# Attention step of a fused vision block: the query/key product in one run behind the shifted scores, and the queries plus maxima ahead of the division

## The chip, the cores and the metric

The kernel runs on one core of one Trainium2 chip. The metric is the device time of the whole program in microseconds, lower is better. Inputs and outputs are fp32 in HBM.

## What is computed

Three layers in a row on 32 images: patches are embedded and joined with 77 text rows (113 rows of 256 per image), then attention with 16 heads of 16, rotary positions and a residual, then a soft mixture of 64 experts with 32 slots each. Only the attention is touched:

```python
h = concatenate([tok(x), txt], axis=1)            # 32 x 113 x 256
n = layernorm(h)
q, k, v = rope(n @ Wq.T), rope(n @ Wk.T), n @ Wv.T # 16 heads of 16
att = softmax(q @ k.T * 16 ** -0.5)                # per image and head, 113 x 113
h = h + (att @ v) @ Wo.T
h = h + ffn(layernorm(h))                          # routed slots, not touched
```

## The kernel before

The program runs in three parts, one behind the other: patch embedding, attention, slots (soft mixture of experts). The attention goes image by image through a software pipeline. Each engine executes the same sequence of steps b = -3 to 31; a step works on several images at once: it normalises image b + 3 (`normalises`), makes the query/key product of image b + 2 (`projects`), turns queries, keys and makes values of image b + 1 (`turns`), does scores and softmax of image b (`scores`), divides and turns back the output of image b - 1 (`finishes`), and projects and adds image b - 2 (`adds`). Steps 5 to 28 are a hardware loop, two steps a turn; the others are written out. Steps 1 to 4 also carry the splitting of `phi`, the slots' weights, on GpSimd and ScalarE.

The order within each engine is written by hand and every engine is an in-order queue; semaphores tie them together. In one step TensorE does: raw scores of image b (`score`, L540); four turns of the previous image's values `ot_sb` into `p_qk` (`turn_values`, L577); turns of the new queries (L555); value product and output projection (L568, `p_row`); the turn of the maxima (L616); turns of the new keys (L555); the first third of the query/key product (L568 into `p_qk`, term 0 of three: high by high parts, two matmuls of 512 columns); the shifted scores (`shifted_score`, L549), which are the queries with the negated row maxima joined in, so that the exponential needs no further subtraction; the other two thirds of the product (four matmuls); the turn back of `on` (L589); the turn of `xn` (L644); and the weighing of the values (L560) behind the exponentials.

VectorE does in the same step: the maxima of the raw scores (L361), the reciprocal and division of the previous image's output `on` (`finish`, L334 and L337), `qmax` = queries plus turned maxima (L371), the residual sum `h_out` (L348), the statistics and `xn` of the layer norm (L378, L380, L383, with GpSimd's L434 and L436 between the last two), the rotary products (L393, L396) and two low parts (L354, L407).

The waits that matter here: `shifted_score` waits for `qmax`; `qmax` waits for the turn of the maxima (`qmax_ps_ok`); `finish` waits for all four turns of the values (`o_ps_ok`); the query/key product writes over `p_qk`, which `finish` reads, so it waits for `on_ok`; the turn of `xn` waits for `xn_ok`; and the turn back of `on` and ScalarE's copies follow those.

Of the kernel before, what the change touches and what calls it, by code (L numbers as in the profile page):

```python
# [24 lines left out]
BATCH, PATCHES, WORDS, C = 32, 36, 77, 256  # L25
# [13 lines left out]
GROUPS = HEADS // GH  # L39
# [27 lines left out]
def val(n):  # L67

    return n if isinstance(n, int) else n.k * n.per + n.rest
# [111 lines left out]
def attend(nc, ctx, lasting, embedded, emb_out, begun, ident_in, first_tile, emb, txt, rope_cos, rope_sin, identity, ident, wqk, wv, wo, phi, slot_bias, phi_parts, h2):  # L181
# [139 lines left out]
    def vector(dve, follow, rest):  # L321
# [9 lines left out]
        def finish(b):  # L331

            dve.wait_ge(o_ps_ok, val(b))
            nc.vector.reciprocal(rz[:], o_ps[:, :, :, DH]).then_inc(rz_ok, 1)  # L334
            dve.wait_ge(rz_ok, val(b))
            wait_for(dve, ont_ps_ok, b - 1)
            nc.vector.tensor_tensor(on[:], o_ps[:, :, :, 0:DH],  # L337
                                    rz[:].unsqueeze(3).broadcast_to([T, GROUPS, GH, DH]),
                                    ALU.mult).then_inc(on_ok, 1)
# [16 lines left out]
        def step(b, half, par, flags):  # L356
            normalises, projects, turns, scores, finishes, adds = flags
            if scores:

                dve.wait_ge(score_ok, val(b + 1))  # L360
                nc.vector.tensor_reduce(maxima[:, :, DH:DH + GROUPS],  # L361
                                        p_score[:, :, 0:GROUPS * T].rearrange("p j (g t) -> p j g t", t=T),
                                        AX_X, ALU.max, negate=True).then_inc(max_ok, 1)
            if finishes:
                finish(b)
            if scores:

                dve.wait_ge(qmax_ps_ok, val(b + 1))
                dve.wait_ge(q_ok, val(b + 1))
                wait_for(dve, shifted_ok, b)  # L370
                nc.vector.tensor_tensor(qmax[:], qt[par][:], p_q[:, 0, 0:T].unsqueeze(1).broadcast_to([128, GROUPS, T]),  # L371
                                        ALU.add).then_inc(qmax_ok, 1)
            if adds:
                add(b, half, par, turns)
            if normalises:

                dve.wait_ge(h_ld[1 - par], val(32 * (half(3) + 1)))
                nc.vector.bn_stats(stats[:], h_in[1 - par][:]).then_inc(stats_ok, 1)  # L378
                dve.drain()
                nc.vector.bn_aggr(mv[:], stats[:]).then_inc(mv_ok, 1)  # L380
                dve.wait_ge(rstd_ok, val(b + 4))
                wait_for(dve, xt_ps_ok, b + 2)
                nc.vector.tensor_scalar(xn[1 - par][:], h_in[1 - par][:], mv[:, 0:1], rstd[:], ALU.subtract,  # L383
                                        ALU.mult).then_inc(xn_ok, 1)
            if isinstance(b, int) and b < 0:
                e_vector(dve, b)
            if projects:

                dve.wait_ge(tables_in, 32)
                dve.wait_ge(qk_ok, val(b + 3))  # L390
                wait_for(dve, stack_ok, 4 * (b + 2))
                qk3 = p_qk[:].rearrange("p (h d) -> p h d", d=DH)
                nc.vector.tensor_tensor(rope_a[:], qk3, cos[:].unsqueeze(1).broadcast_to([T, 2 * HEADS, DH]),  # L393
                                        ALU.mult)
                for e in range(2):
                    last = nc.vector.tensor_tensor(  # L396
                        rope_b[:].rearrange("p h (i e) -> p h i e", e=2)[:, :, :, e],
                        qk3.rearrange("p h (i e) -> p h i e", e=2)[:, :, :, 1 - e],
                        sin[:].rearrange("p (i e) -> p i e", e=2)[:, :, e].unsqueeze(1).broadcast_to(
                            [T, 2 * HEADS, DH // 2]), ALU.mult)  # L400
                last.then_inc(rope_ok, 1)
            if finishes:
                low(b, normalises)
            if normalises:

                dve.wait_ge(xt_hi_ok, val(b + 4))
                nc.vector.tensor_tensor(xt_lo[1 - par][:], xt_ps, xt_hi[1 - par][:].bitcast(F32),  # L407
                                        ALU.subtract).then_inc(xt_lo_ok, 1)
# [124 lines left out]
    def tensor(pe, follow, ahead, rest):  # L533
# [10 lines left out]
        def shifted_score(par):  # L544

            for g in range(GROUPS):
                for j in range(GH):
                    rows = slice(32 * j, 32 * j + DH + GROUPS)
                    last = nc.tensor.matmul(p_score[:, j, g * T:(g + 1) * T], kt[par][rows, g, :], qmax[rows, g, :],  # L549
                                            start=True, stop=True)  # L550
            last.then_inc(shifted_ok, 1)

        def turn_stack(out, par, s, done):
            for g in range(GROUPS):
                last = nc.tensor.transpose(out[:, g, 0:T], stack[par][:, s, GH * g:GH * (g + 1), :], ident[0:T, 0:T])  # L555
            last.then_inc(done, 1)
# [7 lines left out]
        def split_product(out, hi, lo, w_hi, w_lo, terms=range(3)):  # L564
            for n in terms:
                a, w = ((hi, w_hi), (hi, w_lo), (lo, w_hi))[n]
                for k in range(KC):
                    last = nc.tensor.matmul(out, a[:, k, :], w[:, k, :], start=n == 0 and k == 0,  # L568
                                            stop=n == 2 and k == KC - 1)
            return last  # L570

        def turn_values(b, turns):

            pe.wait_ge(ot_ok, val(b))
            pe.wait_ge(rope_ok, val(b + 2) if turns else BATCH)
            for g in range(GROUPS):
                last = nc.tensor.transpose(p_qk[:, 128 * g:128 * g + 128], ot_sb[:, g, :], ident[:, :])  # L577
            last.then_inc(o_ps_ok, 1)

        def project_out(b):  # L580
            pe.wait_ge(ont_lo_ok, val(b - 1))
# [11 lines left out]
        def step(b, half, par, flags):  # L593
# [4 lines left out]
                wait_for(pe, exp_ok, 2 * b)  # L598
                score(par)
            if finishes:  # L600
                turn_values(b, turns)
            if turns:
                pe.wait_ge(stack_ok, val(4 * (b + 2) - 2))
                wait_for(pe, qmax_ok, b)
# [12 lines left out]
            if turns:  # L617
                pe.wait_ge(stack_ok, val(4 * (b + 2)))
                wait_for(pe, ot_ok, b)
                turn_stack(p_k, 1 - par, 1, k_ps_ok)  # L620
            if projects:

                pe.wait_ge(xt_lo_ok, val(b + 3))
                if finishes:
                    pe.wait_ge(on_ok, val(b))
                else:
                    wait_for(pe, rope_ok, b + 2)
                split_product(p_qk[:], xt_hi[par], xt_lo[par], wqk_hi, wqk_lo, (0,))
            if scores:
                pe.wait_ge(qmax_ok, val(b + 1))  # L630
                shifted_score(par)
            if projects:
                split_product(p_qk[:], xt_hi[par], xt_lo[par], wqk_hi, wqk_lo, (1, 2)).then_inc(qk_ok, 1)
            if finishes:
                turn_back(b, turns)
            if isinstance(b, int) and b == BATCH - 1:
# [1045 lines left out]
```

## Time and profile before

| | us |
|---|---|
| median of 3 runs | 952.33 |
| lowest, highest | 952.14, 956.34 |
| profiled execution, own time | 957.78 |
| profiled execution, span | 956.1 |
| TensorE busy | 911.8 (95%) |
| VectorE busy | 725.2 (76%) |
| ScalarE busy | 489.8 (51%) |
| GpSimd busy | 525.9 (55%) |

The profile comes from one execution; its own time holds the span and what lies around it. Busy times are sums over the engine's instructions. TensorE's ends are modelled, so a TensorE that looks busy all the time is not at its peak, and a wait shows best at its weight loads (PEld). The attention's scores run from 36 to about 306 us of the span; the slots' part follows.

### The profile page before, as it was taken

The page shows a single profiled execution, that of the slowest core. Times are in us where ns is not written, and L with a number is a line of the kernel's source. Part 1 is how long each engine was busy: PE and PEld are TensorE (multiplying, and loading weights), DVE is VectorE, ACT ScalarE, POOL GpSimd, SP SyncE. Part 2 cuts the span into 40 slices and gives each one's busy share as a digit, 9 for nine tenths or more (in the row PEclk, how much of TensorE's full clock was granted, in tenths as well). Part 3 has the DMA queues.
Part 4 walks back from the last instruction along what each step waited for, and adds up shares of the span by engine and source line. Part 5 has one row for each costly group of instructions (what it writes and reads, how often), then busy time and mean ns, then how long its engine had stood idle before and what let it go on. Part 6 is the DMA issues. An engine that isn't in the chain of part 4 may idle for free.

```text
span 956.1 us, 21713 instructions
## 1 busy us (share of the span) xinstructions
PE 911.8 (95%) x7668; PEld 750.0 (78%) x7668; DVE 725.2 (76%) x1099; ACT 489.8 (51%) x785; POOL 525.9 (55%) x496
## 2 busy tenths in 40 slices
PE   8989999999999788999999999999999869999997
PEld 7777888888886566788888888888888528888886
DVE  3577787777775887699999999999998834555552
ACT  1255555555553454676676666666664443333331
POOL 1275223333321566699999999999997441100100
PEclk9999999999997889999999999999999979999999
DMA  7501111111110533323223233233257594777660
GB/s 262 187 28 45 44 43 43 43 43 43 42 46 27 114 105 94 118 76 100 71 79 99 66 82 99 62 87 99 62 165 294 188 378 164 231 237 246 222 191 18
DMA packets 99925, 110.98 MB, mean 116 GB/s; under 512 B 12216, under 2 KB 91156, under 8 KB 93860
## 3 DMA queue, kind: packets, MB, share of 16 engines
q1 hardware_dynamic: 97760, 106.23, 36.1%
q0 software_dynamic: 1376, 3.70, 1.0%
q8 instruction: 29, 0.48, 0.2%
q10 hardware_dynamic: 740, 0.41, 0.1%
q14 instruction: 20, 0.16, 0.1%
HBM read 72.06 MB, written 38.21 MB: 115 GB/s over the span
## 4 chain that ended last, share of the span: by engine, by line
PE 86%; DVE 5%; POOL 3%; issue 3%; ACT 2%; DVEq 0%; ACTq 0%; POOLq 0%
PE slots_p_sum L1438 20%; PE slots_logits L1469 16%; PE slots_p_turn L1579 11%; PE slots_p_turn L1587 6%; PE attend_p_qk L568 5%; PE slots_p_turn L1423 5%; PE attend_p_row L568 4%; PE attend_p_score L549 3%; PE attend_p_score L540 3%; PE attend_p_k L560 3%; PE embed_acc L148 3%; PE attend_p_qk L577 2%; PE attend_p_k L555 1%; PE attend_p_q L555 1%; PE slots_logits L1548 1%
## 5 line engine op out<-in xcount | busy, mean ns | idle before, releaser
L1438 PE MATMUL slots_p_sum<-slots_x,slots_disp 128*128 128x256 f32 (+1 forms) x928 | 210.3, 382 | 0.5 <-ACT sums_bias L1261 0.5
L1438 PEld LDWEIGHTS slots_p_sum<-slots_x,slots_disp 128*128 128x128 f32 (+1 forms) x928 | 172.0, 190 | 30.4 <-issue 8.4
L1180 POOL TENSOR_TENSOR slots_comb<-slots_comb,slots_cmax 128x1024 f32<-128x1024 f32 x56 | 108.1, 1949 | 11.4 <-DVE slots_cmax L966 10.0
L1579 PE MATMUL slots_p_turn<-slots_y_parts,slots_hi 128*128 128x512 f32 (+1 forms) x464 | 112.3, 394 | 0.0
L446 POOL TENSOR_TENSOR attend_stack<-attend_rope_a,attend_rope_b 113x128 f32<-113x128 f32 x128 | 54.4, 456 | 88.1 <-DVE attend_rope_b L396 88.1
L1579 PEld LDWEIGHTS slots_p_turn<-slots_y_parts,slots_hi 128*128 128x128 f32 (+1 forms) x464 | 85.0, 188 | 18.7 <-issue 0.8
L1192 POOL TENSOR_TENSOR slots_comb<-slots_comb,slots_csum 128x2048 f32<-128x2048 f32 x27 | 97.7, 3619 | 3.4 <-DVE slots_csum L943 3.4
L1185 POOL TENSOR_TENSOR slots_disp<-slots_disp,slots_dsum 128x2048 f32<-128x2048 f32 x27 | 98.5, 3646 | 0.0
L1227 POOL DMA_DIRECT2D out<-slots_o x29 | 15.9, 548 | 145.4 <-DVE slots_o L1107 145.4
L1469 PE MATMUL slots_logits<-phi_hi,slots_xt_hi 128*128 128x512 f32 x224 | 78.4, 432 | 7.6 <-ACT slots_comb L1291 5.3
L953 DVE TENSOR_TENSOR slots_disp<-slots_logits,slots_dmax 128x512 f32<-128x512 f32 x112 | 77.5, 692 | 4.6
L1276 ACT ACTIVATE slots_comb<-slots_comb 128x1024 f32<-128x1024 f32 x56 | 59.4, 1061 | 35.9 <-POOL slots_comb L1180 35.9
L480 ACT ACTIVATE attend_prob_t<-attend_p_score 113x904 f32<-113x904 f32 x64 | 55.7, 923 | 41.6 <-PE attend_p_score L549 41.6
L1249 ACT ACTIVATE slots_ct<-slots_p_turn 128x512 f32<-128x512 f32 x112 | 62.5, 588 | 25.1 <-PE slots_p_turn L1423 25.1
L361 DVE TENSOR_REDUCE attend_maxima<-attend_p_score 113x16 f32<-113x1808 f32 x32 | 65.3, 2041 | 13.2 <-PE attend_p_score L540 13.2
L948 DVE TENSOR_REDUCE slots_dmax<-slots_logits 128x16 f32<-128x512 f32 x112 | 74.7, 667 | 0.0
L1469 PE MATMUL slots_logits<-phi_hi,slots_xt_lo 128*128 128x512 f32 x224 | 71.9, 402 | 0.0
L1469 PE MATMUL slots_logits<-phi_lo,slots_xt_hi 128*128 128x512 f32 x224 | 71.8, 402 | 0.0
L966 DVE TENSOR_REDUCE slots_cmax<-slots_comb 128x32 f32<-128x2048 f32 x28 | 64.0, 2285 | 8.6 <-ACT slots_comb L1291 8.4
L1291 ACT ACTIVATE slots_comb<-slots_logits 128x512 f32<-128x512 f32 x112 | 61.1, 600 | 7.3 <-DVE slots_disp L953 7.3
L941 DVE TENSOR_REDUCE slots_csum<-slots_comb 128x32 f32<-128x2048 f32 x28 | 63.7, 2275 | 0.0
L1423 PE MATMUL slots_p_turn<-ident,slots_comb 128*128 128x128 f32 x448 | 62.2, 274 | 1.0 <-ACT slots_ct L1249 1.0
(163 smaller groups left out, 1849.5 us busy)
## 6 DMA issues: line engine op xcount, KB each, us to landing
combine_t<-slots_ct SPq DMA_DIRECT2D x224, 128.0 KB, 2.4
slots_comb<-combine_t SPq DMA_DIRECT2D x14, 1024.0 KB, 5.5
slots_ct<-combine_t SPq DMA_DIRECT2D x14, 1024.0 KB, 5.9
slots_spare_w<-wexp SPq DMA_DIRECT2D x6, 1024.0 KB, 6.2
slots_disp<-wexp SPq DMA_DIRECT2D x6, 1024.0 KB, 9.9
expert_w<-wexp SPq DMA_DIRECT2D x4, 1024.0 KB, 10.4
h<-attend_h_out SPq DMA_DIRECT2D x32, 113.0 KB
slots_h_t<-h SPq DMA_DIRECT2D x28, 128.0 KB, 2.2
```

The source lines that it names most:

```text
L361: nc.vector.tensor_reduce(maxima[:, :, DH:DH + GROUPS], p_score[:, :, 0:GROUPS * T].rearrange("p j (g t) -> p j g t", t=T), AX_X, ALU.max, ...
L568: last = nc.tensor.matmul(out, a[:, k, :], w[:, k, :], start=n == 0 and k == 0, stop=n == 2 and k == KC - 1)
L948: nc.vector.reduce_max(dmax[0:rows, bank(b)], logits[0:rows, bank(b), :], AX_X).then_inc(dmax_ok, 1)
L953: nc.vector.tensor_tensor(disp[c % RING][0:rows, bank(b), :], logits[0:rows, bank(b), :], dmax[0:rows, bank(b)].unsqueeze(2).broadcast_to( ...
L966: nc.vector.reduce_max(cmax[0:rows], comb[c % 2][0:rows], AX_X).then_inc(cmax_ok, 1)
L1180: nc.gpsimd.tensor_tensor(m, m, cmax[0:rows, shalf(i)].unsqueeze(2).broadcast_to([rows, SLOTS // 2, EXPERTS]), ALU.subtract).then_inc(csub ...
L1185: nc.gpsimd.tensor_tensor(d, d, dsum[0:rows, 1].unsqueeze(2).broadcast_to([rows, EXPERTS, SLOTS]), ALU.mult).then_inc(disp_ok, 1)
L1192: nc.gpsimd.tensor_tensor(m, m, csum[0:rows, 1].unsqueeze(2).broadcast_to([rows, SLOTS, EXPERTS]), ALU.mult).then_inc(comb_ok, 1)
L1423: last = nc.tensor.transpose(p_turn[q % 2][:, i, 0:rows], weights[:, 128 * e:128 * e + 128], ident[0:rows, 0:rows])
L1438: last = nc.tensor.matmul(p_sum[u % 2][:, i, :], disp[d][part].rearrange("p n s -> p (n s)")[:, 128 * block:128 * block + 128], x[d][part] ...
L1469: last = nc.tensor.matmul(out_b, a[:, k, 0:nrows], wt[:, k, cols], start=i == 0 and k == 0, stop=i == 2 and k == KC - 1)
L1579: return nc.tensor.matmul(p_o[c % 2][0:rows], hi[c % 2][:, e, 0:rows], y_parts[:, e].rearrange("p i c -> p (i c)"), start=e == 0, stop=e = ...
```

## The change

Three moves. On VectorE `finish` (reciprocal and division) goes from ahead of `qmax` to behind it. On TensorE the last of the four turns of the values goes from the start of the step to behind the key turns. And the first third of the query/key product goes from ahead of the shifted scores to behind them, so that the six matmuls stand in one run. No instruction is added or taken away, and the waits go with the instructions that they guard.

```diff
@@ vector, step
-            if finishes:
-                finish(b)
             if scores:
 
                 dve.wait_ge(qmax_ps_ok, val(b + 1))
...
                                         ALU.add).then_inc(qmax_ok, 1)
+            if finishes:
+                finish(b)
             if adds:
                 add(b, half, par, turns)
@@ tensor
-        def turn_values(b, turns):
-
-            pe.wait_ge(ot_ok, val(b))
-            pe.wait_ge(rope_ok, val(b + 2) if turns else BATCH)
-            for g in range(GROUPS):
+        def turn_values(b, turns, parts=range(2)):
+
+            if 0 in parts:
+                pe.wait_ge(ot_ok, val(b))
+                pe.wait_ge(rope_ok, val(b + 2) if turns else BATCH)
+            for g in range(3 * parts[0], (3, GROUPS)[parts[-1]]):
                 last = nc.tensor.transpose(p_qk[:, 128 * g:128 * g + 128], ot_sb[:, g, :], ident[:, :])
-            last.then_inc(o_ps_ok, 1)
+            if 1 in parts:
+                last.then_inc(o_ps_ok, 1)
@@ tensor, step
             if finishes:
-                turn_values(b, turns)
+                turn_values(b, turns, [0])
...
                 turn_stack(p_k, 1 - par, 1, k_ps_ok)
+            if finishes:
+                turn_values(b, turns, [1])
+            if scores:
+                pe.wait_ge(qmax_ok, val(b + 1))
+                shifted_score(par)
             if projects:
 
                 pe.wait_ge(xt_lo_ok, val(b + 3))
...
                     wait_for(pe, rope_ok, b + 2)
-                split_product(p_qk[:], xt_hi[par], xt_lo[par], wqk_hi, wqk_lo, (0,))
-            if scores:
-                pe.wait_ge(qmax_ok, val(b + 1))
-                shifted_score(par)
-            if projects:
-                split_product(p_qk[:], xt_hi[par], xt_lo[par], wqk_hi, wqk_lo, (1, 2)).then_inc(qk_ok, 1)
+                split_product(p_qk[:], xt_hi[par], xt_lo[par], wqk_hi, wqk_lo).then_inc(qk_ok, 1)
             if finishes:
                 turn_back(b, turns)
```

TensorE before, in an even step of the loop, from the turn of the maxima to that of `xn` (`attend_p_score<-attend_qmax` are the shifted scores, `attend_p_qk<-wqk_...` the query/key product):

```order
L616 MATMUL attend_p_q<-ident,attend_maxima 128x113
L618 REGISTER_ALU
L555 MATMUL attend_p_k<-ident,attend_stack 128x113 x4
L568 MATMUL attend_p_qk<-wqk_hi,attend_xt_hi 113x512 x2
L549 MATMUL attend_p_score<-attend_qmax,attend_kt 113x113 x16
L568 MATMUL attend_p_qk<-wqk_lo,attend_xt_hi 113x512 x2
L568 MATMUL attend_p_qk<-wqk_hi,attend_xt_lo 113x512 x2
L589 MATMUL attend_p_row<-ident,attend_on 128x113 x2
```

TensorE with the change, the same piece:

```order
L618 MATMUL attend_p_q<-ident,attend_maxima 128x113
L620 REGISTER_ALU
L555 MATMUL attend_p_k<-ident,attend_stack 128x113 x4
L578 MATMUL attend_p_qk<-ident,attend_ot_sb 113x128
L549 MATMUL attend_p_score<-attend_qmax,attend_kt 113x113 x16
L568 MATMUL attend_p_qk<-wqk_hi,attend_xt_hi 113x512 x2
L568 MATMUL attend_p_qk<-wqk_lo,attend_xt_hi 113x512 x2
L568 MATMUL attend_p_qk<-wqk_hi,attend_xt_lo 113x512 x2
L591 MATMUL attend_p_row<-ident,attend_on 128x113 x2
```

Between the key turns and the shifted scores stood two matmuls of 512 columns; now one turn of the values stands there, and the six of the product follow the shifted scores.

VectorE before, in the loop, from the division to the statistics of the layer norm:

```order
L337 TENSOR_TENSOR attend_on<-attend_p_qk,attend_rz 113x256
L371 TENSOR_TENSOR attend_qmax<-attend_qt,attend_p_q 128x452
L345 REGISTER_ALU
L347 REGISTER_ALU
L348 TENSOR_TENSOR attend_h_out<-attend_p_row,attend_h_res 113x256
L378 BN_STATS attend_stats<-attend_h_in 113x6
```

VectorE with the change, from the maxima to the statistics:

```order
L361 TENSOR_REDUCE attend_maxima<-attend_p_score 113x4x4
L369 TENSOR_TENSOR attend_qmax<-attend_qt,attend_p_q 128x452
L334 RECIPROCAL attend_rz<-attend_p_qk 113x16
L337 TENSOR_TENSOR attend_on<-attend_p_qk,attend_rz 113x256
L345 REGISTER_ALU
L347 REGISTER_ALU
L348 TENSOR_TENSOR attend_h_out<-attend_p_row,attend_h_res 113x256
L378 BN_STATS attend_stats<-attend_h_in 113x6
```

`qmax` follows the maxima directly, and reciprocal and division stand between it and `h_out`.

## Rows read from the trace of the kernel before

**Rows 1.** Busy time (and instructions) of PE, PEld, DVE, ACT, POOL; clock, DMA share, GB/s

```profile
71.69:80.64 8.95, 8.06 (x135) 6.62 (x132) 6.48 (x14) 5.21 (x10) 7.08 (x8) 1.00 0.14 40
88.89:276.58 187.69, 185.63 (x3018) 152.15 (x3014) 146.58 (x300) 98.20 (x184) 56.05 (x138) 1.00 0.15 44
```

**Rows 2.** Timeline of TensorE, steps 13 and 14: start, us, engine, line; [idle before]

```profile
146.13 1.06 PE L540 MATMUL attend_p_score<-attend_kt,attend_qt 16*113 16x113 f32 x32
...
150.78 0.88 PEld L549 LDWEIGHTS attend_p_score<-attend_qmax,attend_kt 20*113 20x113 f32 x32 [0.38 <-DVE attend_qmax L371]
...
152.88 0.24 PEld L644 LDWEIGHTS attend_p_row<-ident,attend_xn 113*128 113x128 f32 x2
...
154.22 1.06 PE L540 MATMUL attend_p_score<-attend_kt,attend_qt 16*113 16x113 f32 x32
...
157.45 0.14 PEld L616 LDWEIGHTS attend_p_q<-ident,attend_maxima 113*128 113x128 f32 x1
...
158.16 0.68 PE L568 MATMUL attend_p_qk<-wqk_hi,attend_xt_hi 128*113 128x512 f32 x2
...
158.78 1.06 PE L549 MATMUL attend_p_score<-attend_qmax,attend_kt 20*113 20x113 f32 x32
...
160.89 0.23 PEld L644 LDWEIGHTS attend_p_row<-ident,attend_xn 113*128 113x128 f32 x2
...
162.47 0.76 PE L540 MATMUL attend_p_score<-attend_kt,attend_qt 16*113 16x113 f32 x20 [0.18 <-issue]
```

**Rows 3.** Chain of work that ended last: the product's last four matmuls of step 14

```profile
159.84 1.11 PE attend_p_qk L568 x4
```

**Rows 4.** Timeline of VectorE, step 14

```profile
155.35 2.04 DVE L361 TENSOR_REDUCE attend_maxima<-attend_p_score 113x16 f32<-113x1808 f32 x1 [0.32 <-PE attend_p_score L540]
...
157.31 0.25 DVE L334 RECIPROCAL attend_rz<-attend_p_qk 113x16 f32<-113x16 f32 x1
...
157.60 0.42 DVE L337 TENSOR_TENSOR attend_on<-attend_p_qk,attend_rz 113x256 f32<-113x256 f32 x1
...
157.94 0.61 DVE L371 TENSOR_TENSOR attend_qmax<-attend_qt,attend_p_q 128x452 f32<-128x452 f32 x1
...
158.47 0.42 DVE L348 TENSOR_TENSOR attend_h_out<-attend_p_row,attend_h_res 113x256 f32<-113x256 f32 x1
...
158.81 0.42 DVE L378 BATCH_NORM_STATS2 attend_stats<-attend_h_in 113x6 f32<-113x256 f32 x1
...
160.42 0.41 DVE L383 TENSOR_SCALAR attend_xn<-attend_h_in,attend_mv,attend_rstd 113x256 f32<-113x256 f32 x1 [0.93 <-POOL attend_rstd L436]
```

**Rows 5.** Timeline of step 3, where the maxima and `xn` are waited for

```profile
66.34 0.26 PE L616 MATMUL attend_p_q<-ident,attend_maxima 113*128 113x113 f32 x1
...
66.64 0.63 DVE L371 TENSOR_TENSOR attend_qmax<-attend_qt,attend_p_q 128x452 f32<-128x452 f32 x1
...
67.19 0.42 DVE L348 TENSOR_TENSOR attend_h_out<-attend_p_row,attend_h_res 113x256 f32<-113x256 f32 x1
67.39 0.88 PEld L549 LDWEIGHTS attend_p_score<-attend_qmax,attend_kt 20*113 20x113 f32 x32 [0.38 <-DVE attend_qmax L371]
...
69.96 0.41 DVE L383 TENSOR_SCALAR attend_xn<-attend_h_in,attend_mv,attend_rstd 113x256 f32<-113x256 f32 x1 [1.75 <-POOL attend_rstd L436]
...
70.43 0.20 PEld L644 LDWEIGHTS attend_p_row<-ident,attend_xn 113*128 113x128 f32 x2 [0.89 <-DVE attend_xn L383]
...
71.69 0.56 PE L540 MATMUL attend_p_score<-attend_kt,attend_qt 16*113 16x113 f32 x12
```

**Rows 6.** Timeline of step 1, at the turn of the maxima

```profile
46.66 2.04 DVE L361 TENSOR_REDUCE attend_maxima<-attend_p_score 113x16 f32<-113x1808 f32 x1 [0.66 <-PE attend_p_score L540]
...
48.76 0.14 PEld L616 LDWEIGHTS attend_p_q<-ident,attend_maxima 113*128 113x128 f32 x1 [0.66 <-DVE attend_maxima L361]
```

**Rows 7.** Timeline of step 31, and the stretch around it as in rows 1

```profile
298.00 1.88 PE L549 MATMUL attend_p_score<-attend_qmax,attend_kt 20*113 20x113 f32 x32 [0.72 <-DVE attend_qmax L371]
...
296.00:300.00 4.00, 3.28 (x40) 2.74 (x39) 2.24 (x5) 0.06 (x1) 0.00 (x0) 0.50 0.02 4
```

## The prediction

> **What bounds the kernel now.** I read the stretches first. In the steady part of the attention TensorE is busy 185.63 of 187.69 us, at a granted clock of 1.00 [rows 1]. Those are the 23 steps b = 6 to 28, so one step takes 8.16 us. VectorE is busy for 146.58 of the same time: it looks like no bound. So the question is what waits inside one step. I take the even step whose raw scores begin at 154.22 and count offsets from there; the next begins at 162.47, and the odd step ahead began at 146.13 [rows 2].
>
> TensorE's rows [rows 2] show no gap but one: the weight load of the shifted scores sits 0.38 us until VectorE's `qmax` is there (150.78 in the odd step; 158.78, offset 4.56, in the even one). TensorE itself does not idle in that time, because one third of the query/key product (two matmuls, 158.16, offset 3.94) was put into just this wait. VectorE's rows [rows 4] are a chain: the maxima end at 3.17, then the reciprocal (3.09), the division `on` (3.38), `qmax` (3.72), `h_out` (4.25), the statistics (4.59) and `xn` (6.20), with a trip to GpSimd that costs 0.93 us of waiting. The weight load of the turn of `xn` stands at 6.67 [rows 2], 0.47 after `xn` starts. In the step at 62.73, where TensorE really did wait for `xn`, that distance is 0.47 too (69.96 to 70.43) [rows 5]. So in the steady step TensorE reaches the turn of `xn` at the very moment when `xn` lets it: **two paths end there together**, TensorE's own work and VectorE's layer norm. Anything that delays either delays the step.
>
> **The change, part by part.**
>
> *One turn of values moved.* A turn of this size, that of the maxima, takes 0.26 us by itself [rows 5] and less in a run, so taking one away brings TensorE at most 0.26 us sooner to the turn of the maxima. That buys nothing in a steady step: this turn's weight load stands at 3.23, which is 0.06 us behind the end of the maxima (155.35 + 2.04 = 157.39, load at 157.45) [rows 2, 4]. At 48.76, where TensorE had waited 0.66 us for the maxima, the distance is also 0.06 (46.66 + 2.04 = 48.70) [rows 6]. The floor is reached already. The moved turn lands behind the key turns, where the product's first third starts now (158.16, offset 3.94), in a gap that the change opens, and costs nothing there either. VectorE's reciprocal waits for it: one turn of 0.26 us from 3.94 ends at 4.20, beside the 4.18 at which VectorE is ready for it (below).
>
> *`qmax` ahead of the division.* `qmax` no longer queues behind the reciprocal and `on`, but it still needs the turned maxima. Where the turn came late [rows 5], `qmax` began 0.30 after it (66.34, 66.64), and the shifted scores 0.75 after that (67.39). From a turn at 3.33 this gives `qmax` at 3.63 and shifted scores at 4.38, where 4.56 stands now: **0.18 us earlier**. Bounds: 0, if the wait costs VectorE what the queue did, and 0.28, for an odd step (shifted scores at 150.78, offset 4.65) [rows 2].
>
> *Query and key products in one run.* The filler leaves the wait. Between the moved turn (4.20 at the latest) and 4.38 TensorE now has nothing. Behind the shifted scores stand six matmuls instead of four. Four take 1.11 us [rows 3], two more **0.55 us**. TensorE would reach the turn of `xn` at 6.67 - 0.18 + 0.55 = 7.04.
>
> *The same swap seen from VectorE.* This part nobody pays for in the diff. VectorE stands still from 3.17 to 3.63, and the reciprocal and the division, which used to fill that time, now follow `qmax` and precede `h_out` and the statistics. By start-to-start distances: `qmax` 3.63, + 0.55 [rows 5] the reciprocal 4.18, + 0.29 `on` 4.47, + 0.34 `h_out` 4.81, + 0.34 statistics 5.15, + 1.61 `xn` 6.76 [rows 4], + 0.47 the turn of `xn` at **7.23**. That is 0.56 later than 6.67, and 0.19 later than TensorE would come by itself. In an odd step the load stands at 152.88, offset 6.75, so there it is 0.48 later; mean 0.52.
>
> `VectorE: DVE Perf Modes` of the Trainium skill says (section "The DRAIN you can't avoid") that the next Vector operation starts only when the one in front has emptied the pipe, though it excepts one that is not held. Here `on` starts at 157.60, runs 0.42 and `qmax` starts at 157.94 [rows 4], 0.08 before its end: the trace goes with the exception. With the plain rule the delay would be the mere standstill of 3.63 - 3.17 = 0.46 in place of 0.56, and the sum about 2 us smaller.
>
> *From the turn of `xn` to the next scores.* Now 1.58 us in the even step, 1.34 in the odd one [rows 2]; in the step that came late it was 1.26 (70.43 to 71.69) [rows 5], since the exponentials were long done. They will be done early here too, so I take off 0.07 (bounds 0 and 0.08). A step gets longer by 0.52 - 0.07 = **0.45 us**, from 8.16 to 8.61.
>
> *How many steps.* b = 5 to 28 are alike: 24 x 0.45 = 10.8. In b = 2 to 4 GpSimd still splits phi, and `xn` waits 1.75 us for GpSimd, 0.82 more than in a steady step [rows 4, 5]; statistics 0.56 us later still come in time, and nothing changes. b = 29 has no layer norm, so TensorE's own path counts: -0.18 + 0.55 = +0.4. b = 30 has no product either: -0.2. b = 1 has no `h_out`: +0.3. Sum 11.3 us. The slots that follow wait for the attention's last rows, and TensorE is their bound, so all of it reaches the end. DMA and the other queues get the same instructions in the same order and are not near the bound.
>
> The profiled execution took 957.78 us with a span of 956.1; the median of the runs is 952.33, 5.45 lower. The sum is a difference, so I set it on the median: 952.33 + 11.3 = **963.6 us** (969.1 on the profiled execution). 0.5% is 4.8 us; less than that a measurement of this kernel does not tell from no change.
>
> **The rivals.**
>
> 1. *TensorE's own path alone* (17%). If VectorE's chain turns out 0.2 us shorter than my distances, the turn of `xn` comes at 7.04: +0.37 even, -0.28 + 0.55 = +0.27 odd, 24 x 0.32 = 8 us less the tail's gain, so **958 to 960**. For it: the two ends are only 0.19 us apart. Against: `xn` already meets TensorE exactly now.
>
> 2. *More waits* (14%). The reciprocal waits for the moved turn longer than I think, or `qmax` for the maxima: 0.2 us more a step, 24 x 0.2 = 5, so **968.5**. The moved turn and the reciprocal are within 0.05 us of each other by my offsets.
>
> 3. *Faster: the product hides* (5%). The shifted scores come 0.18 (even) or 0.28 us (odd) earlier and the exponentials with them. If TensorE's tail in fact waited for the exponentials, the two moved matmuls would fall into that wait, and each step would win 0.23: 24 x 0.23 = 5.5, so **946.8**. It decides once at least 0.55 us of waiting lies behind the shifted scores. Against it: TensorE is busy 98.9% of the stretch [rows 1], and the late step saves at most 0.08 us there.
>
> 4. *No change* (6%). Half of the 0.55 us falls into waits behind the shifted scores, and with the 0.23 us won ahead of them it comes to nearly nothing: 0.55 - 0.27 - 0.23 = 0.05, 24 x 0.05 = 1.2, so **953.5**. It needs the half of rival 3's hidden wait, and the same rows speak against it.
>
> 5. *The clock* (3%). The gap lets the granted clock fall from the upper of its levels, 2.4 GHz, to 1.2. In the step at 71.69 TensorE was busy 8.06 of 8.95 us with two real waits and the clock stayed at 1.00 [rows 1]; the new step has less idle (about 0.6 of 8.6). The shifted scores, 1.06 us in a steady step, took 1.88 at 298.00, where the granted clock was 0.50 [rows 2, 7]. If only they ran so in the 24 steps: 24 x 0.82 = +20 us on top, so **about 983**. `TensorE: Matmul & The Clock Gate` of the Trainium skill (section "Part 1: The HAM clock gate") has the half rate as the default that only activity lifts: a rule that speaks against any new gap; the 1.00 of that step speaks against it here.
>
> My forecast has the remaining 55%; its own range is 961 to 966.
>
> **How the numbers follow.** 8 in 10: from 958 (rival 1's lower end) to 969 (rival 2's), which leaves out rivals 3, 4, 5 and the rim of the others. Faster by over 0.5%: 0.05, rival 3. Within 0.5%, up to 957.1: 0.07, rival 4 and a little of 1. Slower: 0.88.
>
> **What would show it.** In the changed profile a steady step should be 8.5 to 8.7 us; the maxima's turn still at 3.23, `qmax` near 3.63 and waiting for TensorE; the shifted scores near 4.38 with an idle TensorE (not only its loads) of 0.2 to 0.4 us ahead; statistics near 5.15, and the turn of `xn` newly marked as waiting for VectorE, some 0.2 us in 24 steps. If the turn of `xn` shows no wait and the step is 8.5 or less, rival 1 holds. If the step is no longer than 8.16, the product was hidden and my reading of the two tied paths is wrong. Steps b = 2 to 4 should keep their 8.95 us.

## The result and the profile after

The changed kernel is slower: the runs side by side give 965.42 us (median of 4, 962.76 to 968.06) against 954.34 us (median of 4, 952.14 to 958.08), a ratio of 1.0112, interval 1.0062 to 1.0162. When it ran again beside five rounds of the kernel before (experiment 4), the ratio was 1.0085, interval 1.0061 to 1.0108. So the change costs about 8 to 11 us; the second comparison has more runs and the narrower interval, 5.8 to 10.3 us.

The stretches of the changed kernel that answer to [rows 1], the same columns:

```profile
70.72:79.67 8.95, 8.13 (x135) 6.75 (x131) 6.47 (x14) 5.20 (x10) 7.08 (x8) 1.00 0.13 40
88.60:284.98 196.38, 188.71 (x3017) 156.34 (x3014) 148.38 (x300) 100.68 (x184) 56.04 (x138) 1.00 0.14 42
```

Steps 6 to 28 now take 196.38 us in place of 187.69, so a step takes 8.54 us in place of 8.16, at the same granted clock of 1.00. TensorE is busy 96.1% of the time, no longer 98.9%. Step 4, where GpSimd splits phi, still takes 8.95 us. The 23 steps account for 8.7 us and step 5 for 0.7 more.

The two profiled executions differ by less, 961.1 against 956.1 us of span. Outside the steady steps their granted clocks differ: 0.88 before and 1.00 with the change between 36 and 50 us, 0.66 before and 0.92 with the change between 290 and 310 us. Experiment 6 below, which has TensorE's and VectorE's order of before except for one sum, had 0.88 and 0.91 in the same two stretches, so the low clock at the attention's end does not belong to the order of before. What follows therefore compares steps, and the times of the runs.

Timeline of the changed kernel, step 13 (odd, from 148.40) and step 14 (even, from 157.01), the columns of [rows 2, 4]:

```profile
148.40 1.06 PE L540 MATMUL attend_p_score<-attend_kt,attend_qt 16*113 16x113 f32 x32
...
151.62 0.14 PEld L618 LDWEIGHTS attend_p_q<-ident,attend_maxima 113*128 113x128 f32 x1
...
152.07 0.62 DVE L369 TENSOR_TENSOR attend_qmax<-attend_qt,attend_p_q 128x452 f32<-128x452 f32 x1 [0.50 <-PE attend_p_q L618]
...
152.75 1.06 PE L549 MATMUL attend_p_score<-attend_qmax,attend_kt 20*113 20x113 f32 x32 [0.24 <-DVE attend_qmax L369]
...
155.75 0.20 PEld L646 LDWEIGHTS attend_p_row<-ident,attend_xn 113*128 113x128 f32 x2 [0.39 <-DVE attend_xn L383]
...
157.01 1.06 PE L540 MATMUL attend_p_score<-attend_kt,attend_qt 16*113 16x113 f32 x32
...
160.23 0.14 PEld L618 LDWEIGHTS attend_p_q<-ident,attend_maxima 113*128 113x128 f32 x1
...
160.59 0.62 DVE L369 TENSOR_TENSOR attend_qmax<-attend_qt,attend_p_q 128x452 f32<-128x452 f32 x1 [0.41 <-PE attend_p_q L618]
...
161.16 0.26 DVE L334 RECIPROCAL attend_rz<-attend_p_qk 113x16 f32<-113x16 f32 x1
161.27 0.88 PEld L549 LDWEIGHTS attend_p_score<-attend_qmax,attend_kt 20*113 20x113 f32 x32 [0.34 <-DVE attend_qmax L369]
...
162.12 0.42 DVE L378 BATCH_NORM_STATS2 attend_stats<-attend_h_in 113x6 f32<-113x256 f32 x1
...
163.75 0.41 DVE L383 TENSOR_SCALAR attend_xn<-attend_h_in,attend_mv,attend_rstd 113x256 f32<-113x256 f32 x1 [0.93 <-POOL attend_rstd L436]
...
164.21 0.20 PEld L646 LDWEIGHTS attend_p_row<-ident,attend_xn 113*128 113x128 f32 x2 [0.33 <-DVE attend_xn L383]
...
165.47 0.77 PE L540 MATMUL attend_p_score<-attend_kt,attend_qt 16*113 16x113 f32 x20
```

The reader should see four things. The maxima's turn still loads its weights at offset 3.22 (160.23). `qmax` (L369) now starts at 3.58 in the even step, where it was 3.72, and the shifted scores at 4.26, where they were 4.56. Everything else on VectorE is later: the statistics at 5.11 (4.59), `xn` at 6.74 (6.20). And the turn of `xn` (L646) at 7.20 now says what it waits for: 0.33 us of idle loads, VectorE's `xn`. In the 23 steady steps that wait is there each time, where the kernel before has no such row; the waits of the changed kernel (us in total, times, longest):

```profile
PEld attend_p_row L646 <- DVE attend_xn L383: 8.2, 23, 0.4
```

The chain of waits of the changed kernel, step 13, shows the same as a path (start, us, what):

```profile
151.78 0.17 PE attend_p_q L618
...
152.07 0.62 DVE attend_qmax L369
...
153.37 0.38 DVE attend_h_out L348
...
154.70 0.56 POOL attend_rstd L436
...
155.28 0.42 DVE attend_xn L383
...
155.75 0.41 PE attend_p_row L646 x2
156.16 0.92 PE attend_p_k L560 x32
```

Before the change this chain went through TensorE without a break, of which the four product matmuls are one piece [rows 3]. Now it leaves TensorE behind the turn of the maxima, goes through `qmax`, reciprocal, division, `h_out`, GpSimd and `xn`, and comes back 3.8 us later. The product's six matmuls, longer in one piece, are not on it.

### The profile page after: what moved, and what is told of

Its sections match the earlier page's. It is cut to its first block, busy times and chain, and to the rows that moved or that the text cites. A ratio compares the mean times of both kernels' runs of the same rounds, so it can differ in the third digit from the quotient of the medians.

```text
span 961.1 us, 21713 instructions
## 1 busy us (share of the span) xinstructions
PE 908.1 (94%) x7668; PEld 749.4 (78%) x7668; DVE 727.2 (76%) x1099; ACT 492.7 (51%) x785; POOL 525.9 (55%) x496
## 4 chain that ended last, share of the span: by engine, by line
PE 76%; DVE 10%; POOL 5%; issue 4%; ACT 2%; DVEq 1%; DMA 1%; SPq 0%; POOLq 0%; ACTq 0%
PE slots_p_sum L1440 20%; PE slots_logits L1471 16%; PE slots_p_turn L1581 11%; PE slots_p_turn L1589 6%; PE slots_p_turn L1425 5%; PE attend_p_row L568 4%; PE attend_p_score L540 3%; PE attend_p_k L560 3%; PE embed_acc L148 2%; DVE attend_qmax L369 2%; POOL attend_rstd L436 2%; PE attend_p_qk L578 1%; PE attend_p_q L555 1%; PE attend_p_row L646 1%; DVE attend_xn L383 1%
## 5 line engine op out<-in xcount | busy, mean ns | idle before, releaser
L434 POOL TENSOR_TENSOR attend_mv<-attend_mv,attend_eps 113x1 f32<-113x1 f32 x32 | 6.1, 189 | 114.1 <-DVE attend_mv L380 114.1
```

## The experiments

A step means the mean of steps 6 to 28: the distance from the raw scores of step 6 to those of step 29, over 23. Ratios are against the kernel before on the same chip.

| | step, us | ratio to before (interval) |
|---|---|---|
| before | 8.160 | 1 |
| changed | 8.538 | 1.0112 (1.0062 to 1.0162) |
| 1: product in one run alone | 8.305 | 1.0048 (1.0033 to 1.0064) |
| 2: changed, sum behind statistics | 8.213 | 1.0012 (0.9996 to 1.0028) |
| 3: changed, four of six matmuls | 8.539 | 1.0081 (1.0059 to 1.0103) |
| 4: changed again | 8.545 | 1.0085 (1.0061 to 1.0108) |
| 5: before, a spare VectorE operation | 8.300 | 1.0043 (1.0025 to 1.0060) |
| 6: before, sum behind statistics | 8.160 | 1.0009 (0.9995 to 1.0023) |
| 7: before, one matmul ahead | 8.082 | 0.9982 (0.9970 to 0.9994) |
| 8: 7 with the sum behind statistics | 8.079 | 0.9967 (0.9952 to 0.9982) |
| 9: before, division moved alone | 9.484 | 1.0349 (1.0332 to 1.0366) |
| 10: changed, all turns in front | 8.563 | 1.0110 (1.0092 to 1.0129) |

**Experiment 1: TensorE's product move alone.** VectorE's order and the turns stay as before.

```diff
+            if scores:
+                pe.wait_ge(qmax_ok, val(b + 1))
+                shifted_score(par)
             if projects:
...
-                split_product(..., (0,))
-            if scores: shifted_score(par)
-                split_product(..., (1, 2)).then_inc(qk_ok, 1)
+                split_product(p_qk[:], xt_hi[par], xt_lo[par], wqk_hi, wqk_lo).then_inc(qk_ok, 1)
```

> The kernel before, with only the query/key product in one run behind the shifted scores; VectorE's order and the four turns of the values stay. Two-paths theory (TensorE's own work and VectorE's chain to xn end together in a steady step of before): TensorE's path alone is longer by two matmuls, 0.45 to 0.55 us a step, and qmax is no earlier, so a step grows from 8.16 to 8.55 to 8.65 us and the time by 9 to 12 us, as much as the whole change; xn itself stays near offset 6.2 to 6.3 and nothing waits for it. Rival (only the division's new place on VectorE costs time): less than 2 us. Rival (the matmuls hide behind waits for the exponentials): no change.

Step 14 of experiment 1 and its steady stretch:

```profile
157.25 1.06 PE L540 MATMUL attend_p_score<-attend_kt,attend_qt 16*113 16x113 f32 x32
...
160.96 0.61 DVE L371 TENSOR_TENSOR attend_qmax<-attend_qt,attend_p_q 128x452 f32<-128x452 f32 x1
...
161.62 0.88 PEld L549 LDWEIGHTS attend_p_score<-attend_qmax,attend_kt 20*113 20x113 f32 x32 [0.59 <-DVE attend_qmax L371]
161.63 1.06 PE L549 MATMUL attend_p_score<-attend_qmax,attend_kt 20*113 20x113 f32 x32 [0.38 <-DVE attend_qmax L371]
...
163.45 0.41 DVE L383 TENSOR_SCALAR attend_xn<-attend_h_in,attend_mv,attend_rstd 113x256 f32<-113x256 f32 x1 [0.93 <-POOL attend_rstd L436]
...
164.19 0.23 PEld L642 LDWEIGHTS attend_p_row<-ident,attend_xn 113*128 113x128 f32 x2
...
165.53 0.67 PE L540 MATMUL attend_p_score<-attend_kt,attend_qt 16*113 16x113 f32 x16
```

```profile
90.80:281.82 191.02, 181.36 (x3018) 154.66 (x3014) 146.63 (x300) 100.78 (x184) 56.30 (x138) 1.00 0.14 43
```

A step grew by 0.145 us, 961.22 against 955.77 us: 5.5 us, neither the 9 to 12 us that I expected nor nothing. `qmax` (3.71) and `xn` (6.20) stand where they stood. But the shifted scores came at 4.38, not at 4.56, with `qmax` unmoved. So in the kernel before they did not wait for `qmax` alone, although the profile puts their idle loads down to it: the filler itself held them up by 0.18 us (experiment 7 moves only its second matmul away and has 4.38 too). From the shifted scores to the turn of `xn` it takes 2.57 us (161.62 to 164.19) against 2.11 [rows 2], so two more matmuls cost 0.46. Six take 1.57 us in this run's chain where four took 1.11 [rows 3]. Net +0.28 at the turn of `xn`. The tail from there to the next scores gave 0.24 of it back in the even step (1.34 against 1.58 us) and nearly nothing in the odd one.

**Experiment 2: the changed kernel with `h_out` behind the statistics.** The sum (0.34 us start to start) goes into VectorE's wait for GpSimd.

```diff
-            if adds:
+            if adds and not normalises:
                 add(b, half, par, turns)
...
                 nc.vector.bn_aggr(mv[:], stats[:]).then_inc(mv_ok, 1)
+                if adds:
+                    add(b, half, par, turns)
                 dve.wait_ge(rstd_ok, val(b + 4))
```

> The changed kernel, with the residual sum h_out moved behind the statistics, into VectorE's wait for GpSimd, which takes 0.34 us out of the chain from qmax to xn. Theory (VectorE's chain sets the turn of xn in the changed kernel): the turn of xn, now at 7.20 to 7.35, comes at 6.9 to 7.0, the wait for xn goes, and a step falls from 8.53 to 8.2 to 8.3 us: 5 to 8 us faster than the changed kernel, so 2 to 6 us slower than before. Rival (TensorE's product is the bound): no change against the changed kernel.

Step 14 (from 154.17) and the steady stretch of experiment 2:

```profile
158.95 0.42 DVE L378 BATCH_NORM_STATS2 attend_stats<-attend_h_in 113x6 f32<-113x256 f32 x1
...
160.58 0.41 DVE L385 TENSOR_SCALAR attend_xn<-attend_h_in,attend_mv,attend_rstd 113x256 f32<-113x256 f32 x1 [0.41 <-POOL attend_rstd L438]
...
161.04 0.20 PEld L648 LDWEIGHTS attend_p_row<-ident,attend_xn 113*128 113x128 f32 x2
```

```profile
88.34:277.24 188.90, 184.61 (x3017) 156.52 (x3014) 151.41 (x300) 100.78 (x184) 56.28 (x138) 1.00 0.14 43
```

The turn of `xn` loads at 6.87 with no wait noted, and a step falls from 8.54 to 8.21 us. The time is 956.88 us, 6.9 less than the changed kernel and within 0.3% of before; I had expected to stay 2 to 6 us above it. One 0.42 us operation in another place takes back nearly all of the loss: VectorE's chain made it. It still isn't far away: in this step the load comes 0.46 us behind the start of `xn`, the distance that it has when it waits, and so it does in the odd steps. The two paths are tied again.

**Experiment 3: the changed kernel with two matmuls fewer.** Left out of queries and keys is the product of the rows' high part with the weights' low part.

```diff
-                split_product(p_qk[:], xt_hi[par], xt_lo[par], wqk_hi, wqk_lo).then_inc(qk_ok, 1)
+                split_product(p_qk[:], xt_hi[par], xt_lo[par], wqk_hi, wqk_lo, (0, 2)).then_inc(qk_ok, 1)
```

> The changed kernel with four of the six matmuls of the query/key product; the high part of the rows by the low part of the weights is left out of queries and keys. Theory (VectorE's chain sets the turn of xn): TensorE waits longer at the turn of xn, some 0.6 to 0.7 us a step, and a step stays at 8.5 to 8.55 us, so the time is within 2 us of the changed kernel. Rival (TensorE's product is the bound): 0.45 us a step less, 11 us faster than the changed kernel.

Step 14 (from 155.39) and the steady stretch of experiment 3:

```profile
162.13 0.41 DVE L383 TENSOR_SCALAR attend_xn<-attend_h_in,attend_mv,attend_rstd 113x256 f32<-113x256 f32 x1 [0.94 <-POOL attend_rstd L436]
...
162.59 0.20 PEld L646 LDWEIGHTS attend_p_row<-ident,attend_xn 113*128 113x128 f32 x2 [0.79 <-DVE attend_xn L383]
```

```profile
87.04:283.44 196.40, 178.07 (x2971) 148.39 (x2967) 148.39 (x300) 100.70 (x184) 56.27 (x138) 1.00 0.14 42
```

A step is 8.539 us: not a hundredth less than with six. The 0.46 us of work turned into waiting (0.79 us of idle loads in place of 0.33), and `xn` and its turn stand at the same offsets, 6.74 and 7.20. In the steady steps of the changed kernel the product's length costs nothing.

**Experiment 4: the changed kernel again**, beside the other three.

> The changed kernel once more on the chip of the other three, to compare with: 0.8 to 1.4% above before; steps of 8.47 us (even) and 8.60 us (odd) again.

963.79 us, steps of 8.47 (even) and 8.61 us (odd): as expected.

**Experiment 5: the kernel before with 0.33 us more on VectorE.**

```diff
+                nc.vector.bn_stats(spare[:], h_in[1 - par][:])
                 nc.vector.bn_stats(stats[:], h_in[1 - par][:]).then_inc(stats_ok, 1)
```

> The kernel before with one more VectorE instruction a step, ahead of the statistics: the same statistics once more into a spare tile (0.42 us, 0.33 start to start), on a path that nobody reads. Two-paths theory (xn meets TensorE exactly in a steady step of before): xn and the turn of xn come 0.33 us later, the tail behind it gives 0.1 to 0.2 back, a step grows from 8.16 to 8.3 to 8.45 us: 4 to 7 us slower than before. Rival (VectorE, busy 6.4 of 8.16 us, has slack): within 1 us of before.

Step 14 (from 155.34) and the steady stretch of experiment 5:

```profile
161.87 0.41 DVE L385 TENSOR_SCALAR attend_xn<-attend_h_in,attend_mv,attend_rstd 113x256 f32<-113x256 f32 x1 [0.93 <-POOL attend_rstd L438]
...
162.34 0.20 PEld L646 LDWEIGHTS attend_p_row<-ident,attend_xn 113*128 113x128 f32 x2 [0.29 <-DVE attend_xn L385]
```

```profile
88.90:279.80 190.90, 189.05 (x3017) 153.11 (x3013) 153.54 (x323) 100.62 (x184) 56.09 (x138) 1.00 0.14 43
```

959.53 us, a step of 8.300: +0.14. `xn` starts at 6.53 and its turn at 7.00, waiting: +0.33 at the turn, of which the tail (from there to the next scores) gave back more than half. The 3.6 us lie just under the expected 4 to 7. In the profiled execution step 4 took 10.06 us in place of 8.95, as the granted clock was 0.66 between 71 and 76 us; the steady steps ran at 1.00. VectorE, busy 78% of the steady steps before, had no room for one more short operation at this place.

**Experiment 6: the kernel before with `h_out` behind the statistics**, the edit of experiment 2 on the kernel before.

> The kernel before with the residual sum h_out moved behind the statistics, nothing else: 0.34 us of slack for xn. Two-paths theory: TensorE's own work is the other path, so a step stays at 8.10 to 8.16 us, within 1.5 us of before. Rival (VectorE's chain alone bounds the kernel before): a step falls by 0.2 to 0.3 us, 5 to 7 us faster.

```profile
88.20:275.88 187.68, 185.53 (x3017) 152.09 (x3014) 148.70 (x300) 98.21 (x184) 56.05 (x138) 1.00 0.14 44
```

The stretch shows 187.68 us where it was 187.69: no gain, 8.160 us a step. Slack for `xn` alone buys nothing, since TensorE's own work ends at the same place. Experiments 5 and 6 together are the two tied paths of the prediction: more on one costs, less on one brings nothing.

**Experiment 7: one filler matmul in place of two**, all else as before.

```diff
-                split_product(..., (0,))
+                split_product(..., range(1))
             if scores: shifted_score(par)
-                split_product(..., (1, 2)).then_inc(qk_ok, 1)
+                split_product(..., range(1, 6)).then_inc(qk_ok, 1)
```

(Here `split_product` takes numbers of matmuls, 0 to 5, in place of terms.)

> The kernel before with one of the product's six matmuls ahead of the shifted scores in place of two. Theory from the product alone (shifted scores at 4.38 there against 4.56 before, though qmax came no earlier: the second filler matmul runs past qmax and holds them up): one filler of 0.23 us ends before qmax is there, the shifted scores come at 4.38 to 4.42, five matmuls follow: turn of xn about where it is, 6.65 to 6.8; a step of 8.05 to 8.15 us, 0 to 3 us faster than before. Rival (the shifted scores wait for qmax alone, the filler is free): +0.23 us a step on TensorE's path, 5 us slower.

Step 14 and the steady stretch of experiment 7:

```profile
151.92 1.06 PE L540 MATMUL attend_p_score<-attend_kt,attend_qt 16*113 16x113 f32 x32
...
155.63 0.61 DVE L371 TENSOR_TENSOR attend_qmax<-attend_qt,attend_p_q 128x452 f32<-128x452 f32 x1
...
155.85 0.45 PE L569 MATMUL attend_p_qk<-wqk_hi,attend_xt_hi 128*113 128x512 f32 x1
...
156.30 1.06 PE L549 MATMUL attend_p_score<-attend_qmax,attend_kt 20*113 20x113 f32 x32
...
158.12 0.41 DVE L383 TENSOR_SCALAR attend_xn<-attend_h_in,attend_mv,attend_rstd 113x256 f32<-113x256 f32 x1 [0.94 <-POOL attend_rstd L436]
...
158.62 0.23 PEld L645 LDWEIGHTS attend_p_row<-ident,attend_xn 113*128 113x128 f32 x2
```

```profile
87.16:273.05 185.89, 185.55 (x3017) 154.66 (x3014) 146.57 (x300) 99.84 (x184) 56.30 (x138) 1.00 0.15 45
```

With one matmul ahead (155.85, 0.45 us) the shifted scores stand at 4.38, as with none (experiment 1), and five matmuls follow instead of six. A step is 8.082 us, 0.08 less than before; the time, 954.07 against 955.97 us, is 0.18% lower. Against experiment 1 one matmul ahead saves 0.22 us a step, its whole length: the first matmul of the filler is free. The second saves 0.23 behind the shifted scores and delays them by 0.18: the turn of `xn` stands at 6.70 here and at 6.67 with two. The 0.08 us a step come from the tail of the even step (1.39 in place of 1.58 us).

**Experiment 8: experiment 7 with `h_out` behind the statistics.**

> e7 with the residual sum behind the statistics as well, so that xn can't hold TensorE. If e7 is held by xn (turn of xn at xn + 0.47), this one is faster by up to 0.1 us a step, 2 us; if TensorE's own work bounds e7, the two are equal. Against before: 0 to 4 us faster.

```profile
90.39:276.20 185.81, 185.43 (x3017) 154.67 (x3014) 148.75 (x300) 99.61 (x184) 56.07 (x138) 1.00 0.14 44
```

8.079 us a step, the same within 0.01; 953.45 us, ratio 0.9967. TensorE is busy 99.8% of the stretch, so its own work bounds it. This is the fastest of all kernels here, faster than both the kernel before and the changed one, if only by a third of a per cent. Its lead over experiment 7 is not shown by the steps.

**Experiment 9: VectorE's move alone.** `finish` behind `qmax`, TensorE as before.

```diff
-            if finishes:
-                finish(b)
             if scores:
...
                                         ALU.add).then_inc(qmax_ok, 1)
+            if finishes:
+                finish(b)
```

> The kernel before with VectorE's move alone: qmax ahead of reciprocal and division, TensorE's order as before. Theory: the product's first third stands in TensorE's queue ahead of the shifted scores and waits for on, which now ends near offset 4.86; the shifted scores come at 5.4 to 5.6 in place of 4.56, and the tail gives 0.1 to 0.2 back: a step of 8.8 to 9.05 us, 15 to 22 us slower than before. So VectorE's move is not to be had without TensorE's. Rival (qmax earlier wins by itself): no slower than before.

Step 13 of experiment 9, and two stretches with the columns of [rows 1]:

```profile
157.23 1.06 PE L540 MATMUL attend_p_score<-attend_kt,attend_qt 16*113 16x113 f32 x32 [0.20 <-issue]
...
161.86 0.42 DVE L337 TENSOR_TENSOR attend_on<-attend_p_qk,attend_rz 113x256 f32<-113x256 f32 x1
...
162.43 0.69 PE L568 MATMUL attend_p_qk<-wqk_hi,attend_xt_hi 128*113 128x512 f32 x2 [1.21 <-DVE attend_on L337]
...
163.05 1.06 PE L549 MATMUL attend_p_score<-attend_qmax,attend_kt 20*113 20x113 f32 x32
...
164.04 1.06 PE L568 MATMUL attend_p_qk<-wqk_lo,attend_xt_hi 128*113 128x512 f32 x2
```

```profile
100.00:140.00 40.00, 35.16 (x595) 28.62 (x594) 28.13 (x58) 18.78 (x36) 10.93 (x27) 1.00 0.13 39
140.00:200.00 60.00, 52.73 (x798) 43.05 (x797) 40.13 (x79) 26.21 (x49) 15.15 (x38) 0.94 0.12 36
```

989.43 us, 3.5% slower: 33.7 us, where 15 to 22 were expected. The filler (162.43) waits 1.21 us for `on`, which ends at offset 5.05, and the shifted scores behind it come at 5.82. A step with a full clock takes 9.3 us (two of them from 101.47 to 120.03), more than the 9.05 of my expectation. `on` ended 0.2 us later than I had put it in the odd steps and on time, at 4.87, in the even ones; and the tail, from which I had expected 0.1 to 0.2 us, gave nothing back (1.54 to 1.60 us in the even steps, 1.32 to 1.34 in the odd ones at full clock). Three of the 23 steps took 10.8: from 164.04 on two matmuls of the product last 1.06 us where they last 0.72 in a steady step, and the granted clock of 140 to 200 us is 0.94. The waits are the same in the steps of 9.3 and of 10.8 us, so the low clock explains about 1.5 us in each of the three and the waits the rest. VectorE's move and the product's belong together: with the division behind `qmax`, the filler can't stay where it was.

**Experiment 10: the changed kernel with all four turns of the values in front.**

```diff
-                turn_values(b, turns, [0])
+                turn_values(b, turns)
...
-            if finishes:
-                turn_values(b, turns, [1])
```

> The changed kernel with all four turns of the values at the start of the step again. Theory (the turn of the maxima waits for the maxima in any case, the moved turn lies in a gap): a step within 0.05 us of the changed kernel's 8.54, the time within 2 us of it. Rival (the moved turn holds up the reciprocal): 0.1 us a step or more, 2 to 3 us faster than the changed kernel. Rival (the moved turn brought the maxima forward): as much slower.

8.563 us a step against 8.538 and 8.545: the moved turn wins 0.02 us a step, which the times of the runs are too coarse to show (1.0110 against 1.0112 and 1.0085). The weights of the maxima's turn load at 3.22 in both kernels, but the turn itself starts at 3.33 with all four in front (162.97 in the step from 159.64) and at 3.23 in the changed kernel (160.24), and `qmax` at 3.62 and 3.58. Beside the other two moves it is the one that pays, and it pays next to nothing.

## Why the prediction was right, and where it was not

Forecast were 963.6 us on the median of 952.33, so +11.3 us; measured were +11.1 between medians, and +8.0 us in the more exact comparison of experiment 4 (955.77 to 963.79), whose interval ends at 10.3. That 11.3 and 11.1 meet is luck: the sum was 2 us too high by the steps (9.4 measured) and 3 by the runs. The sign holds, and so does the mechanism that sets the step, VectorE's chain to `xn`. Three terms of the sum were off: the delay of the turn of `xn` (0.52 us forecast, 0.57 measured), the tail behind it, and the steps outside the loop. Step by step:

*Two paths end together at the turn of `xn`.* Shown by experiments 1 and 5, where a longer path of either kind costs, and 6, where a shorter one gains nothing.

*The division in its new place delays `xn`.* Forecast: `qmax` 3.63, statistics 5.15, `xn` 6.76, its turn 7.23. Measured in the even step: 3.58, 5.11, 6.74, 7.20. In the odd step the turn comes at 7.35: `qmax` starts 0.09 later, at 3.67 (152.07), and `on` follows the reciprocal by 0.37 in place of 0.29. Why the odd step is later at these two places, before the change too, no run settles. Experiments 2 and 3 show that this chain sets the step, and the product's length does not. By the plain reading of the Trainium skill's `VectorE: DVE Perf Modes`, section "The DRAIN you can't avoid", the delay would have been 0.46 us (0.41 from the measured 3.58); the turn moved by 0.53 (even) and 0.60 (odd), so the trace again goes with that page's exception for an instruction that is not held.

*The moved turn buys nothing.* Forecast from the weight load, which does stay at 3.22; the turn itself starts 0.10 earlier and `qmax` 0.04 (experiment 10). In time that is 0.02 us a step.

*The shifted scores come earlier.* Forecast 0.18 us, bounds 0 and 0.28; measured 0.30 in both kinds of step, outside the bounds. The step failed in its cause: I read the idle loads ahead of the shifted scores as a wait for `qmax`, as the profile names it, and experiment 1 shows that 0.18 us of it was the filler. `qmax`'s own move won 0.12 (4.38 to 4.26). The 0.75 us from `qmax` to the shifted scores came from a step with the filler in it [rows 5]; in the changed kernel it is 0.68. The trace of the kernel before had the answer in step 30 (from 284.58), which has no product and so no filler. There the shifted scores follow the same `qmax` (3.71) at 4.38, and TensorE itself is idle for 0.41 us:

```profile
288.29 0.61 DVE L371 TENSOR_TENSOR attend_qmax<-attend_qt,attend_p_q 128x452 f32<-128x452 f32 x1
288.96 1.06 PE L549 MATMUL attend_p_score<-attend_qmax,attend_kt 20*113 20x113 f32 x32 [0.41 <-DVE attend_qmax L371]
```

The idle TensorE of 0.2 to 0.4 us that was to show ahead of the shifted scores is there in the odd steps (0.24, at 152.75) and not noted in the even ones.

*TensorE's own path.* Forecast +0.37 at the turn of `xn` in the even step, from 0.55 for two matmuls, half of what four take. They cost 0.46, so not all of those 1.11 us grow with the number, and with the shifted scores 0.30 earlier the net is +0.16 to 0.2: experiment 2, where this path and VectorE's end together, has the turn at 6.87 and a step of 8.21, +0.05. Rival 1's 958 to 960 us was thus too high as well; had VectorE's chain been short enough, the change would have cost 1 to 2 us.

*The tail.* Taken off were 0.07 us a step (bounds 0 and 0.08). From the load of `xn`'s turn to the next scores it is now 1.26 us in both kinds of step, against 1.58 (even) and 1.34 (odd): 0.32 and 0.08, mean 0.20. This is the term that made the sum too high: 0.38 us a step where 0.45 was forecast, 8.7 us in 23 steps. The prediction's own rows had it, 1.58 us in the even step against 1.26 in the late one, but the 0.07 was taken from the odd step alone. The excess goes with the loop's branch back: step 28 is even too, but the loop ends with it, and its tail is 1.34 in the kernel before and in experiments 6 and 9. Of the even step's 0.32 us, the profile of before notes up to 0.18 as "issue" ahead of the next scores. That a TensorE which waits gives its sequencer time to catch up would explain why it shrinks, but this is not shown, and experiment 9 speaks against it as it stands: TensorE waits 1.0 us ahead of the filler in its even steps, and their tail is still 1.54 to 1.60.

*The steps outside.* Steps 2 to 4 hardly changed, as forecast: 9.22, 8.95, 8.95 us against 9.18, 8.96, 8.95. Step 5 lost 0.68 (forecast 0.45). Step 1 lost 0.10 (forecast 0.3). Step 29 was forecast at +0.4 and came out at -0.06 (7.94 against 8.00), by the same error on TensorE's path. Step 30, forecast at -0.2, gained nothing: 7.84 us, and 7.83 in experiment 6, where no filler stands in it either (the 8.21 of the kernel before hold the lower clock from 291.7 on). So the 0.5 us forecast for steps 1, 29 and 30 were about nothing.

*The clock* stayed at 1.00 in the steady steps, so rival 5 fell here. In experiment 9, at waits of 1.0 to 1.2 us a step, the granted clock was 0.94 over 60 us. The Trainium skill (`TensorE: Matmul & The Clock Gate`, "Part 1: The HAM clock gate") has it that the chip grants the full rate for activity only. Experiment 9 agrees with that in part: 20 of its 23 steady steps had the same waits and kept the full rate.

## What to carry to other kernels

Work that fills a wait is free only as far as it ends before the wait does: the first matmul of the filler was free, the second held up what stood behind it by 0.18 of its own 0.23 us, and the profile put that delay down to the wait. Before an operation is moved on an engine with idle time, follow what comes behind it to the next thing that another engine waits for; 0.33 us more on a 78% busy VectorE cost 0.14 us a step here, as much as the product's move on TensorE (experiments 5 and 1). And where two paths are tied, lengthen each of them: either costs. Shortening one alone gains nothing, which is easily taken for a path that does not matter.

## What was not expected of the hardware

The tail of the even step shrank by 0.19 to 0.32 us in the changed kernel and in experiments 1, 2, 3, 5 and 7, where TensorE waits for `xn` or has at most one filler matmul ahead of the shifted scores. It did not in experiments 6 and 9, which have both filler matmuls and no wait behind them, although TensorE waits 1.0 us and more ahead of the filler in 9. In experiment 9 the granted clock fell for stretches although TensorE was busy 88% of the time; in step 4 of the kernel before, at 90%, it stayed at 1.00 [rows 1], and in the first stretch of experiment 9, at 88% too, it stayed at 1.00 as well. And in step 4 of experiment 5 it fell behind nearly the waits with which the kernel before kept it. What decides between these is not settled here.
